# Edge pass of a graph layer: strips of 384 edges with 32-column one-hots, and a float32 table

**Profile.** One profiled execution on the slowest core, in us unless ns is written; L12 is line 12 of the kernel. 1 busy time (PEld: TensorE's weight loads), 2 busy tenths in 40 slices (PEclk: granted clock), 3 DMA queues, 4 the chain that ended last, 5 costly groups with the idle time before them and its releaser, 6 DMA issues. The chain is left out here.

```text
span 1586.1 us, 31290 instructions
## 1 busy us (share of the span) xinstructions
PE 1377.5 (87%) x11377; PEld 1217.5 (77%) x11377; DVE 789.6 (50%) x1615; ACT 641.3 (40%) x1384; POOL 1022.9 (64%) x1010
## 2 busy tenths in 40 slices
PE   0079988989899998899899999999977679999997
PEld 0068877878777777777788989989863279999997
DVE  8444444545444444445243444444216646666665
ACT  4432222323222222222243333333217666676764
POOL 7477777777777777777777777777744323333432
PEclk9999999999999999999999999999997789999998
DMA  9776666666666666666777777777725010000001
GB/s 198 205 253 210 209 210 197 222 197 222 210 206 211 208 209 200 204 207 207 218 233 233 235 240 239 240 241 234 243 85 156 4 61 21 25 19 25 20 19 34
DMA packets 127198, 270.01 MB, mean 170 GB/s; under 512 B 25536, under 2 KB 78470, under 8 KB 127078
## 3 DMA queue, kind: packets, MB, share of 16 engines
q1 hardware_dynamic: 80816, 153.03, 31.9%
q0 software_dynamic: 39888, 108.97, 22.5%
q10 hardware_dynamic: 6375, 6.40, 1.2%
HBM read 249.11 MB, written 19.23 MB: 169 GB/s over the span
## 5 line engine op out<-in xcount | busy, mean ns | idle before, releaser
L514 POOL DMA_INDIRECT gring<-xn_table,src_sb x831 | 840.1, 1011 | 256.0 <-issue 254.5
L884 PE MATMUL bank<-e,s 128*128 128x256 f32 x1662 | 411.3, 395 | 0.0
L884 PEld LDWEIGHTS bank<-e,s 128*128 128x128 f32 x1662 | 307.8, 193 | 56.8 <-issue 1.7
L891 PE MATMUL bank<-s,gring 128*128 128x128 f16 x3324 | 217.3, 221 | 73.0 <-DMA gring<-xn_table,src_sb 72.9
L891 PEld LDWEIGHTS bank<-s,gring 128*128 128x128 f16 x3324 | 191.9, 99 | 104.2 <-DMA gring<-xn_table,src_sb 95.8
L584 ACT ACTIVATE fl<-bank 128x256 f32<-128x256 f32 x84 | 32.2, 384 | 553.3 <-PE bank L891 553.3
L868 PEld LDWEIGHTS bank<-fl_t,wg 128*128 128x128 f32 x1344 | 163.1, 192 | 6.0 <-ACT fl_t L584 1.3
L868 PE MATMUL bank<-fl_t,wg 128*128 128x128 f32 x1344 | 163.7, 275 | 1.4 <-DVE acc_y L1256 1.1
L584 ACT ACTIVATE s<-s 128x640 f16<-128x640 f32 x167 | 122.5, 734 | 99.5 <-PE bank L891 53.6
L1242 DVE TENSOR_TENSOR s<-iota,rel 128x640 f32<-128x640 f32 x167 | 135.0, 809 | 24.3 <-PE bank L884 23.9
L573 POOL TENSOR_TENSOR rx<-vex,half 125x2 f32<-125x2 f32 x25 | 17.7, 708 | 182.3 <-DVE nmx L1514 182.3
(11 more groups left out here) (225 smaller groups left out, 2421.5 us busy)
## 6 DMA issues: line engine op xcount, KB each, us to landing
e<-edges SPq DMA_DIRECT2D x166, 640.0 KB, 4.4
gring<-xn_table,src_sb POOLq DMA_INDIRECT x831
xch<-x SPq DMA_DIRECT2D x50, 125.0 KB
xch<-x SPq DMA_DIRECT2D x25, 250.0 KB
base_rows<-xch ACTq DMA_DIRECT2D x25, 250.0 KB
out<-res SPq DMA_DIRECT2D x25, 250.0 KB
acc_y<-x SPq DMA_DIRECT2D x5, 1120.0 KB
xn_table<-gring SPq DMA_DIRECT2D x10, 560.0 KB
```

What stands on the lines that cost most here:

```text
L514: pool.indirect_dma_start(out=gring[:, row, :], out_offset=None, in_=table, in_offset=bass.IndirectOffsetOnAxis(ap=index, axis=0),).then_i ...
L884: mm = pe.matmul(bank_of[:, D:2 * D], lhsT=s32[:, k, :], rhs=e32[:, row, :], start=k == 0, stop=k == last, skip_group_check=True)
L891: mm = pe.matmul(bank_of[:, c * W:(c + 1) * W], lhsT=gring[:, row, j * D + c * P:j * D + (c + 1) * P], rhs=s16[:, k, :], start=False, stop ...
```

**Old kernel.**

- time, median of 3 runs: 1589.86 us (1582.69 to 1589.96)
- profiled execution, its own time: 1587.91 us
- its span: 1586.1 us
- PE busy: 1377.5 us (87%)
- POOL busy: 1022.9 us (64%)
- DVE busy: 789.6 us (50%)
- ACT busy: 641.3 us (40%)
- DMA moved: 270.01 MB, mean 170 GB/s

**Computes.**

```python
xn = layernorm(x)
# the edge pass computes this
m   = xn[src] @ weights[:256] + edge_attr @ weights[256:]
deg = segment_sum(ones, dst, 6250)
h   = segment_sum(m * norm(deg)[dst], dst, 6250) + h_bias
# node work, carried along with the edge pass
x = x + h + mix(xn)      # mix: q, k, v over all nodes, k'v folded to one matrix, then a gelu block
x = x + ffn(layernorm(x))  # eight experts, two chosen, layer norm at the end
```

**Patch.** A strip is 384 edges (three tiles of 128); its one-hot is 32 columns wide, relative to the strip's first node. Four strips make a group of twelve tiles (70 groups, 277 strips), and each strip sums into its own 32 partitions of one PSUM bank. The gathered row and the edge row of an edge lie side by side in one ring slot, so one float32 matmul of 512 columns takes both. The table is float32, stored straight from the normalised `x` in a layout with ten contiguous rows a partition; the weight loads are queued behind it. The degree sums are three float32r matmuls a group, in the bank of the projection. Sums are added strip by strip. The node work follows its own clock of quarter steps (`q`, three a group): a `kv` tile every second step, a `mix` chunk every third, reading normalised rows from the table. A fallback for wider strips is rewritten; the inputs here do not take it.

```diff
-        table = nc.dram_tensor("xn_table", [N, 2 * D], F16, kind="Internal").ap()
+        table = nc.dram_tensor("xn_table", [N, D], F32, kind="Internal").ap()
...
-        gring = sbe("gring", [P, HS * HT, 2 * D], F16)
-        e32 = sbe("e32", [P, HS * HT, D])
-        s32 = sbe("s32", [P, GT, W])
-        s16 = sbe("s16", [P, GT, W], F16)
+        ring = sbe("ring", [P, RS, ST, 2 * D])
+        s32 = sbe("s32", [P, 3, GT, W], F32R)
...
+            for b in range(NB):
+                sp.wait_ge(s_xn, (BLK - BLK_POOL) * (b + 1))
+                sp.wait_ge(s_xnp, BLK_POOL * (b + 1))
+                for a, z in ((0, 112), (112, TN)):
+                    sp.dma_start(by_node(table)[a:z, b * BLK:(b + 1) * BLK, :], x_all[a:z, b * BLK:(b + 1) * BLK, :]).then_inc(s_tab, 16)
...
+                    rows = edges[t * GE:(t + 1) * GE, :].rearrange("(j p k) d -> p j k d", p=P, k=TS)[:, :, i, :]
+                    sp.dma_start(ring[:, u, :, D:2 * D], rows).then_inc(s_e[u], 16)
...
             pool.wait_ge(s_src, 16)
+            pool.wait_ge(s_rel, 1)
+            pool.wait_ge(s_tab, TABLE_DONE)
+            for q in range(NQ):
+                t, i = divmod(q, TS)
+                wait_past(pool, s_seg, q - RS + 1)
+                for j in strips(t):
+                    c = column(t, j, i)
+                    gather(ring[:, q % RS, j, 0:D], src_sb[:, c:c + 1], s_gat[q % RS])
...
+            def strip_sums(q):
+                t, i = divmod(q, TS)
+                u = q % RS
+                if i == 0:
+                    pe.wait_ge(s_hot, t + 1)
+                    wait_past(pe, s_fl, t - 1)
+                pe.wait_ge(s_e[u], loaded(q))
+                pe.wait_ge(s_gat[u], arrived(q))
+                for j in strips(t):
+                    mm = pe.matmul(ps_seg[t % 2][j * W:(j + 1) * W, :], lhsT=s32[:, t % 3, j * TS + i, :].bitcast(F32), rhs=ring[:, u, j, :],
+                                   start=i == 0, stop=i == TS - 1, skip_group_check=True)
+                mm.then_inc(s_seg, 1)
...
             def project(t):
...
+                for i in range(TS):
+                    pe.matmul(ps_y[:, KC * P:KC * P + n], lhsT=ones_r[:, :], rhs=hot[:, 0:len(strips(t)), i, :], start=i == 0, stop=i == TS - 1)
                 pe.wait_ge(s_flt, t + 1)
-                wait_past(pe, s_acc, t)
                 projection().then_inc(s_pj, 1)
-            def degrees(mine, last):
-                for k in mine:
-                    pe.matmul(ps_deg[0:1, 0:W], lhsT=ones16[:, :], rhs=s16[:, k, :], start=k == 0, stop=k == last)
-            def edge_rows(bank_of, pairs, last):
-                for k, row in pairs:
-                    mm = pe.matmul(bank_of[:, D:2 * D], lhsT=s32[:, k, :], rhs=e32[:, row, :], start=k == 0, stop=k == last, skip_group_check=True)
-            def node_rows(bank_of, pairs, last):
-                for k, row in pairs:
-                    for j in range(2):
-                        for c in range(KC):
-                            mm = pe.matmul(bank_of[:, c * W:(c + 1) * W], lhsT=gring[:, row, j * D + c * P:j * D + (c + 1) * P],
-                                           rhs=s16[:, k, :], start=False, stop=k == last and j == 1, skip_group_check=True)
...
             def sums(t):
                 v.wait_ge(s_pj, t + 1)
+                for j in strips(t):
+                    b = v.value_load(brow[0:1, t * ST + j:t * ST + j + 1], min_val=0, max_val=NPAD - W)
+                    wait_past(v, s_acc, strips_before(t) + j)
+                    v.tensor_tensor(acc[:, :, ds(b, W)], acc[:, :, ds(b, W)],
+                                    ps_y[:, 0:3 * P].rearrange("p (c n) -> p c n", c=3)[:, :, j * W:(j + 1) * W], ALU.add).then_inc(s_acc, 1)
```

More of the change, by code:

```diff
@@ L25 @@
 CW = 256
-GT = 10
-HT = GT // 2
-GE = P * GT
[L29 to L34, removed]
+W = 32
+ST = P // W
+TS = 3
+SE = P * TS
+GT = ST * TS
+GE = P * GT
+FS = E // SE
+FULL = FS * SE
+FRESH = E - FULL
+NS = FS + 1
+NG = -(-NS // ST)
+NQ = NG * TS
+COLS = NS * TS
+assert (NG - 1) * ST + 1 == NS
+RS = 6
+NPAD = N + W + 6
+PASSES = -(-N // P)
 HEADS = 8
@@ L44 @@
 BLK_POOL = 2
[L45 to L50, removed]
+NB = NT // BLK
+XS = 3
+KV0 = 2
+FOLD = KV0 + 2 * NT + 4
+MIX0 = FOLD + 5
+GAP = 12800
 MASKED = 1.0e6
@@ L135, in gps_layer @@
         bkv = sbk("bkv", [TN, 2 * D])
-        work = sbk("work", [TN, 2, 2 * D])
-        xc, kvn = (work[:, j, :] for j in range(2))
+        xc = sbk("xc", [TN, 2 * D])
+        kvn = sbk("kvn", [TN, 2, 2 * D])
         lnst = sbk("lnst", [TN, 4, GR])
         hrows = sbk("hrows", [TN, D])
-        iota_i = sbk("iota_i", [P, W], I32)
-        bcol_w = sbk("bcol_w", [NG, P])
+        iota_i = sbk("iota_i", [P, P], I32)
         wmean = sbk("wmean", [P, KC * GR])
@@ L250, in gps_layer @@
         s_sums, s_br = (sem(f"s_{n}") for n in ("sums", "br"))
-        s_ge, s_gi, s_gg, s_ga, s_gv, s_gp, s_pass, s_carry = (sem(f"s_{n}") for n in (
-            "ge", "gi", "gg", "ga", "gv", "gp", "pass", "carry"))
+        s_ge, s_gi, s_gg, s_gv, s_gp, s_pa, s_pp, s_pv, s_carry = (sem(f"s_{n}") for n in (
+            "ge", "gi", "gg", "gv", "gp", "pa", "pp", "pv", "carry"))
         s_np, s_na, s_nd, s_y, s_fs, s_fv, s_sdn, s_rst, s_r2, s_mean, s_kept = (
@@ L269, in gps_layer, with strips, column, arrived @@
         block = ctx.enter_context(nc.Block())
[L271 to L288, removed]
+        TABLE_DONE = 32 * NB
+        def strips(t):
+            return range(ST) if t < NG - 1 else range(1)
+        def column(t, j, i):
+            return (t * ST + j) * TS + i
+        def arrived(q):
+            u = q % RS
+            return 16 * sum(len(strips(p // TS)) for p in range(u, q + 1, RS))
+        def loaded(q):
+            return 16 * (q // RS + 1)
+        def strips_before(t):
+            return ST * t
+        def kv_at(q, lag):
+            n, r = divmod(q - KV0 - lag, 2)
+            return n if r == 0 and 0 <= n < NT else None
+        def mix_at(q, lag):
+            c, r = divmod(q - MIX0 - lag, 3)
+            return c if r == 0 and 0 <= c < NC else None
         def xslot(n):
             return n % XS
+        def kv_rows(n):
+            return 16 * (n // XS + 1)
         def mix_rows(c):
-            return 16 * (len(range(xslot(c), NT, XS)) + c // XS + 1)
-        PER_PASS = (NG - 1) * GT + 1
-        def general(eng, group, start=None, end=None, finish=None):
+            return 16 * len(range(xslot(c), NT, XS)) + 32 * (c // XS + 1)
+        PER_PASS = (NG - 1) * GT + TS
+        GE_PASS = 16 * (NG - 1) + 32
+        def general(eng, group, start=None, end=None, before=None):
             eng.wait_ge(s_rel, 1)
@@ L305, in general @@
             with eng.If(ok < 1):
-                with eng.Fori(0, PASSES - 1) as k:
+                if before is not None:
+                    before()
+                with eng.Fori(0, PASSES) as k:
                     if start is not None:
                         start(k)
-                    with eng.Fori(0, NG - 1) as i:
-                        group(k * NG + i, i, ALL)
-                    group(k * NG + (NG - 1), NG - 1, range(1))
+                    with eng.Fori(0, NG - 1) as g:
+                        group(k * NG + g, k, g, GT)
+                    group(k * NG + (NG - 1), k, NG - 1, TS)
                     if end is not None:
                         end(k)
-                if finish is not None:
-                    finish((PASSES - 1) * NG)
         def node_chunks(eng, step):
@@ L337, in _ @@
         def _(sp):
-            sp.dma_start(e32[:, :, :].rearrange("p k d -> p (k d)")[:, 0:NG * GT].bitcast(I32), dst_l).then_inc(s_dst, 16)
-            for b in range(NT // BLK):
-                rows = x[b * BLK * TN:(b + 1) * BLK * TN, :].rearrange("(t p) d -> p t d", p=TN)
+            by_node = lambda a: a.rearrange("(p t) d -> p t d", t=NT)
+            sp.dma_start(dst_i, dst_l).then_inc(s_dst, 16)
+            for b in range(NB):
                 for a, z in ((0, 112), (112, TN)):
-                    sp.dma_start(x_all[a:z, b * BLK:(b + 1) * BLK, :], rows[a:z]).then_inc(s_x[b], 16)
+                    sp.dma_start(x_all[a:z, b * BLK:(b + 1) * BLK, :], by_node(x)[a:z, b * BLK:(b + 1) * BLK, :]).then_inc(s_x[b], 16)
@@ new lines, in _, with edge_load @@
+            sp.wait_ge(s_rel, 1)
+            def edge_load(q):
+                t, i = divmod(q, TS)
+                u = q % RS
+                wait_past(sp, s_seg, q - RS + 1)
+                if t < NG - 1:
+                    rows = edges[t * GE:(t + 1) * GE, :].rearrange("(j p k) d -> p j k d", p=P, k=TS)[:, :, i, :]
+                    sp.dma_start(ring[:, u, :, D:2 * D], rows).then_inc(s_e[u], 16)
+                else:
+                    rows = edges[FULL + i:E:TS, :]
+                    sp.dma_start(ring[0:rows.shape[0], u, 0, D:2 * D], rows).then_inc(s_e[u], 16)
@@ new lines, in kv_load, with mix_load @@
+            def kv_load(n):
+                wait_past(sp, s_xt, n - XS + 1)
```

(244 more changed lines are left out.)

421 lines of the change are left out of this document (132 added, 289 removed).

**Forecast.** The prediction took GpSimd's 831 back-to-back gathers, not TensorE, to bound the edge pass. From 1590 us it took 30 for an earlier first gather and 13 for shorter gathers: about 1545 us, between 1505 and 1575.

**After the run.** Run time went down by 2.2%.

| | before | after |
|---|---|---|
| time, median | 1586.74 us (1582.69 to 1590.05, 10 runs) | 1549.91 us (1545.93 to 1558.93, 9 runs) |
| ratio, 95% interval | | 0.9777 (0.9756 to 0.9799) |
| profiled execution, its span | 1586.1 us | 1546.3 us |
| first and last gather start | 80.4 and 1172.5 us | 54.0 and 1134.6 us |
| PE busy | 1377.5 us | 1120.5 us |

The time fell by 37 us. The spans differ by 39.8 us, and the gathers' first and last starts place all but 1.9 us of that: the first gather is 26.4 us earlier, and the stretch from first to last is 11.5 us shorter (1080.6 us for 1092.1).

A forecast was written before the change was run, and what follows sets the result against it.

The forecast's parts named there:

- The gathers bound the pass, TensorE does not: Edge pass: GpSimd's 831 back-to-back gathers set its length, 840.1 us busy and 254.5 us of issue gaps, and stay.
- Some 30 us ahead of the pass: Prelude: table stores go ahead of the weight loads, so the first gather starts at 50 us for 80.4, 30 earlier.
- 1.30 us a gather, 13 us gained: Edge pass: less VectorE traffic stretches gathers less, 1.30 us each for 1.314, 1,080 us for 831, about 13 us gained.
- Strips at 411 us by pairs or 823 end to end: TensorE's edge pass: 703.6 us of work becomes 32-column matmuls, 823 us end to end, 411 us if strips overlap by pairs.
- the way to the other side: Rival: strips run end to end, TensorE gains some 120 us with 73 us idle and bounds; about 1,625 us, slower 0.13.

**Why the prediction was right.**

The time, 1549.9 us for a forecast of 1545 (its terms, 1590 - 30 - 13, give 1547), came out near the sum, and the main cause is the one it named: the edge pass is as long as GpSimd's 831 indirect gathers, and the kernel became faster because the first of them starts 26.4 us earlier (54.0 us for 80.4) and the last one follows 1080.6 us behind it for 1092.1. Point by point:

- **The gathers bound the pass, TensorE does not.** Right. With every strip matmul issued twice, 250 us more of matmuls and, as the rest got faster, 94 us more of TensorE's busy time, the kernel took 1556.6 us, 0.5% more. With one gather in four left out it took 1413.6 us. And in the kernel before the gathers waited 1.5 us in all for buffers that TensorE frees.
- **Some 30 us ahead of the pass.** 26.4 us. The forecast had the first gather at 50 us, bound by the normalising; GpSimd's last normalised rows ended at 40 us, ScalarE's at 43, and the gathers then waited for the last stores, which landed at 54. Moving the weight loads behind the stores in the kernel before (and laying two of them out in whole rows), alone, brought the first gather 13 us forward but only 9 us at the end, since TensorE's first tile there came later (95.4 us for 86.2), behind weights and node rows in the same queue, and the ring of gathered rows holds only 20 tiles. The rest of the 26.4 us comes with what else the prelude changed, the float32 table without halves and loads in long rows, which were not tried apart; the early start lasts because the strips start without the weights, at 65.9 us.
- **1.30 us a gather, 13 us gained.** 1080.6 / 831 = 1.300 us, 11.5 us gained (1092.1 - 1080, the forecast's own figures, is 12). The cause it named, VectorE's one-hots, was right, but the size is in part luck, a balance that the forecast did not have. The gathers themselves lost 25.3 us, because those that start beside a VectorE instruction with two SBUF inputs are stretched (1.13 to 1.19 us for 0.95) and the shorter one-hots leave fewer of them. Putting 124 us of one-hot work back, into an unused tile, raised the mean gather from 980 to 1018 ns and the time to 1569.8 us. Against that stand 19.8 us of new waits for ring slots, 13.7 of them net of gaps between gathers that they take in, a term the forecast left out.
- **The new wait.** Part of it is the slots for the node rows that `mix` reads, cut from four to three: a load waits for the store of three chunks before, with the edge loads behind it in one queue (252 us of queue time, 2.7 us with four slots). With four slots the kernel took 1536.5 us, 0.9680 of the kernel before for 0.9777, and the gathers' wait fell from 21.3 to 13.1 us; that the gain in time came by way of this wait is likely, not shown. What holds the rest was not settled.
- **Strips at 411 us by pairs or 823 end to end.** They overlap by fours: 266 us in the trace. So the way to the other side, strips end to end on TensorE and 1625 us (its own 1590 + 120 - 73 would be 1637), did not open; twice the strips, 492 us in the trace of that run, did not open it either. TensorE's 384 us of saved matmuls (703.6 less 266.2 for the strips and 53.2 for the degree sums) bought nothing at the end: its busy time fell by 257 us, and the rest went into other work, as the mean granted clock fell from 0.973 to 0.866. The projection rose from 163.7 to 216.6 us though its groups fell from 84 to 70.

**What to carry to other kernels.**

Find the engine that runs back to back before costing a change on a busier-looking one: TensorE was 87% busy and 257 us of its busy time went away for nothing, while 26 us of an earlier start and 25 us of less contention on GpSimd, less some 14 us of new waits, set the result. When the bound is a queue of gathers, look at what stretches a gather, at when the first one can go, and at whatever sits in the same queue as the loads that free its ring. An earlier start is worth only as much as the buffer between it and the next engine's first step.

**What the runs showed of the hardware.**

- Four fp32 matmuls of 32 columns into the four quarters of one PSUM bank ran side by side: 1.07 us for the four at a granted clock of 1.00, where four end to end would take 3.96 us by an estimate from the 128-column ones of the kernel before. At a granted clock of 0.51 the four took 1.94 us.
- A gather of 128 rows took 0.947 us plus 0.30 us of issue in every kernel, and 1.13 to 1.19 us on average when it started beside a VectorE instruction with two SBUF inputs; beside one that read a PSUM bank it was not stretched (0.95 us).
- More work on TensorE made its other work cheaper: with the strips doubled the granted clock between 200 and 560 us rose from 0.83 to 0.95 and the projection fell from 216.6 to 150.1 us.
